# State-space scan: the product with C and the sum over states on GpSimd

### What is the reference?

```python
dA = jnp.exp(soft_clamp(dt[..., None] * A[None, None], -8.0, 8.0, 0.5))
dB = dt[..., None] * B_param[:, :, None, :]
...
def step(h, inp):
    dAt, dBt, xt, Ct = inp
    h = dAt * h + dBt * xt[..., None]
    h_norm = jnp.sqrt(jnp.sum(h * h, axis=(1, 2), keepdims=True))
    scale = jnp.minimum(20.0 / (h_norm + 1e-08), 1.0)
    h = h * scale
    y = jnp.einsum('bdn,bn->bd', h, Ct) + Dp * xt
    return (h, y)
_, ys = jax.lax.scan(step, h0, (dA_t, dB_t, x_t, C_t))
```

### What was edited?

GpSimd multiplies the states by C, in place of VectorE, and then adds the product to the sum, so it has two operations for each state. It reads C from SBUF: ScalarE copies C there from PSUM into one of two halves (c_sb), after the decay of that state. VectorE issues the input product of the next state ahead of the scan of the present one. A scan now waits for GpSimd's product of two states before.

```diff
--- before.py
+++ after.py
@@ -1017,6 +1017,7 @@
 
         sel = k_words[0:96, 6144:8192].bitcast(BF16).rearrange("p (r m) -> p r m", m=P)
         d_a, u_in, h_st, hc = (q_words[:, i * 2048:(i + 1) * 2048].rearrange("p (i t) -> p i t", i=2) for i in range(4))
+        c_sb = k_words[:, 3072:5120].rearrange("p (i t) -> p i t", i=2)
         a_neg, a16 = small[:, 10:12, :], small[:, 12:14, :]
         n_max = small[0:1, 14, 0:B]
 
@@ -1026,10 +1027,10 @@
                 tag + "_prep", "in var_ready stats_ready h_ready ht_full ht_ready raw_full v_ready abs_done l_ready "
                 "xn_ready th_ready dt_done hi_done bc_done d_link a_link a_in a_exp a_done")
             sm = (var_ready, stats_ready, h_ready, ht_full, ht_ready)
-            (bb_full, cb_full, u_done, da_ready, scan_done, sq_ready, sq_used, hc_done, y_added, norm_read, flag_ready,
-             s_link, t_link, y_ready, yt_full, yt_read) = signals(
-                tag, "bb_full cb_full u_done da_ready scan_done sq_ready sq_used hc_done y_added norm_read flag_ready "
-                "s_link t_link y_ready yt_full yt_read")
+            (bb_full, cb_full, u_done, da_ready, scan_done, sq_ready, sq_used, c_copied, hc_done, hc_used, y_added, norm_read,
+             flag_ready, s_link, t_link, y_ready, yt_full, yt_read, b_copied, u_pool) = signals(
+                tag, "bb_full cb_full u_done da_ready scan_done sq_ready sq_used c_copied hc_done hc_used y_added "
+                "norm_read flag_ready s_link t_link y_ready yt_full yt_read b_copied u_pool")
             wdt, wbc, a_log = wq[:, 0, :], wk[:, 0, 0:2 * N_ST], wk[:, 1, 0:N_ST]
             a_f = a_neg.rearrange("p a b -> p (a b)")
             a16_f = a16.rearrange("p a b -> p (a b)")
@@ -1139,14 +1140,13 @@
                             ins = pe.matmul(psum[0:1, 4 + c, :], ones_b[:, :],
                                             sq[:, n % 2, c * CH:(c + 1) * CH], start=n == 0, stop=n == N_ST - 1)
                         ins.then_inc(sq_used, 1)
-
                     for n in range(N_ST):
                         pe.wait_ge(u_done, N_ST * b + n)
                         for c in range(CPB):
                             ins = pe.matmul(psum[:, c, :], sel[0:96, n, :], bc[0:96, ds(b * S + c * CH, CH)],
                                             start=True, stop=True)
                         ins.then_inc(bb_full, 1)
-                        pe.wait_ge(hc_done, N_ST * b + n)
+                        pe.wait_ge(c_copied, N_ST * b + n)
                         for c in range(CPB):
                             ins = pe.matmul(psum[:, 2 + c, :], sel[0:96, N_ST + n, :], bc[0:96, ds(b * S + c * CH, CH)],
                                             start=True, stop=True)
@@ -1172,29 +1172,39 @@
                         settled(act)
                         link(act.activation(d_a[:, n % 2, :], seq(dt, b), ACT.Tanh, scale=a16_f[:, n:n + 1]))
                         act.activation(d_a[:, n % 2, :], d_a[:, n % 2, :], ACT.Exp, scale=16.0).then_inc(da_ready, 1)
+                        act.wait_ge(cb_full, N_ST * b + n + 1)
+                        act.wait_ge(hc_done, N_ST * b + max(n - 1, 0))
+                        act.activation(c_sb[:, n % 2, :].rearrange("p (c t) -> p c t", c=CPB), psum[:, 2:4, :], ACT.Copy)\
+                           .then_inc(c_copied, 1)
                         if n:
                             squares(n - 1)
                     squares(N_ST - 1)
 
             def dve_scan(dve):
+                two = lambda a: a.rearrange("p (c t) -> p c t", c=CPB)
+
+                def inputs(b, n):
+                    i = N_ST * b + n
+                    dve.wait_ge(bb_full, i + 1)
+                    if n >= 2:
+                        dve.wait_ge(scan_done, i - 1)
+                    dve.tensor_tensor(two(u_in[:, n % 2, :]), psum[:, 0:2, :], two(seq(dtx, b)), ALU.mult)\
+                       .then_inc(u_done, 1)
+
                 dve.wait_ge(dt_done, 2 * B)
                 with dve.Fori(0, B) as b:
+                    inputs(b, 0)
                     for n in range(N_ST):
                         i = N_ST * b + n
-                        two = lambda a: a.rearrange("p (c t) -> p c t", c=CPB)
-                        dve.wait_ge(bb_full, i + 1)
-                        dve.tensor_tensor(two(u_in[:, n % 2, :]), psum[:, 0:2, :], two(seq(dtx, b)), ALU.mult)\
-                           .then_inc(u_done, 1)
+                        if n + 1 < N_ST:
+                            inputs(b, n + 1)
                         dve.wait_ge(u_done, i + 1)
                         dve.wait_ge(da_ready, i + 1)
                         dve.wait_ge(sq_ready, N_ST * b + max(n - 1, 0))
+                        dve.wait_ge(hc_done, N_ST * b + max(n - 1, 0))
                         dve.tensor_tensor_scan(h_st[:, n % 2, :], d_a[:, n % 2, :], u_in[:, n % 2, :], 0.0,
                                                ALU.mult, ALU.add).then_inc(scan_done, 1)
-                        dve.wait_ge(scan_done, i + 1)
-                        dve.wait_ge(cb_full, i + 1)
-                        dve.wait_ge(y_added, N_ST * b + max(n - 1, 0))
-                        dve.tensor_tensor(two(hc[:, n % 2, :]), psum[:, 2:4, :], two(h_st[:, n % 2, :]), ALU.mult)\
-                           .then_inc(hc_done, 1)
+                    dve.wait_ge(scan_done, N_ST * (b + 1))
                     dve.wait_ge(sq_used, N_ST * (b + 1))
                     dve.tensor_reduce(small[0:1, 14, ds(b, 1)], psum[0:1, 4:6, :], AX.XY, ALU.max).then_inc(norm_read, 1)
                 dve.wait_ge(norm_read, B)
@@ -1207,13 +1217,19 @@
             def pool_scan(pool):
                 with pool.Fori(0, B) as b:
                     for n in range(N_ST):
-                        pool.wait_ge(hc_done, N_ST * b + n + 1)
+                        i = N_ST * b + n
+                        pool.wait_ge(c_copied, i + 1)
+                        pool.wait_ge(scan_done, i + 1)
+                        settled(pool)
+                        pool.tensor_tensor(hc[:, n % 2, :], c_sb[:, n % 2, :], h_st[:, n % 2, :], ALU.mult)\
+                            .then_inc(hc_done, 1)
+                        pool.wait_ge(hc_done, i + 1)
+                        if n:
+                            pool.wait_ge(y_added, i)
                         settled(pool)
                         if n == 0:
                             ins = pool.tensor_copy(seq(y_t, b), hc[:, 0, :])
                         else:
-                            pool.wait_ge(y_added, N_ST * b + n)
-                            settled(pool)
                             ins = pool.tensor_tensor(seq(y_t, b), seq(y_t, b), hc[:, n % 2, :], ALU.add)
                         ins.then_inc(y_added, 1)
 
```

### Where does the old version spend its time?

The page is one execution under the profiler, slowest core; times in us unless marked ns, Lnnn a source line. Parts: engine busy times, 40 slices in busy tenths (PEclk is TensorE's granted clock), DMA queues, the critical chain, the costliest instruction groups (busy, mean ns, idle before and its releaser), DMA issues.

```text
span 3848.9 us, 54876 instructions
## 1 busy us (share of the span) xinstructions
PE 3139.2 (82%) x17528; PEld 1323.2 (34%) x17528; DVE 2664.3 (69%) x5187; ACT 1682.5 (44%) x2192; POOL 381.5 (10%) x327
## 2 busy tenths in 40 slices
PE   4599999899974444465999998999748999999996
PEld 1133444366641000121444343666521222222224
DVE  7677777255547999886777772555578887878843
ACT  1045555633215555310555555332101666666673
POOL 5100000000001333350000000000040000000001
PEclk8589999999986555575999998999865999999997
DMA  3300110000000000022010000000060011111000
GB/s 86 88 17 17 25 25 17 1 1 0 0 10 0 0 0 0 16 57 78 17 25 25 17 17 1 1 0 1 6 148 19 20 25 30 30 28 30 18 5 26
DMA packets 63563, 89.03 MB, mean 23 GB/s; under 512 B 11240, under 2 KB 38376, under 8 KB 62568
## 3 DMA queue, kind: packets, MB, share of 16 engines
q1 hardware_dynamic: 63320, 85.86, 9.0%
HBM read 59.87 MB, written 22.54 MB: 21 GB/s over the span
## 4 chain that ended last, share of the span: by engine, by line
PE 61%; DVE 22%; issue 9%; POOL 3%; ACT 2%; SPq 1%; DMA 1%; DVEq 0%; POOLq 0%; ACTq 0%
PE psum L394 15%; PE psum L461 13%; PE psum L732 11%; PE psum L488 9%; DVE q_stack L1191 6%; PE psum L721 6%; DVE m_max L526 5%; DVE m_max L528 4%; DVE q_stack L1186 2%; ACT e_t L619 2%; PE psum L397 1%; PE psum L492 1%; PE psum L202 1%; PE psum L427 1%; PE psum L903 1%
## 5 line engine op out<-in xcount | busy, mean ns | idle before, releaser
L619 ACT ACTIVATE e_t<-psum 128x1024 f32<-128x1024 f32 (+3 forms) x1280 | 1105.0, 897 | 711.6 <-PE psum L488 383.2
L394 PE MATMUL psum<-k_stack,q_stack 96*128 96x512 bf16 (+3 forms) x2560 | 883.3, 379 | 181.5 <-DMA k_stack<-k_dram 69.5
L526 DVE TENSOR_REDUCE m_max<-psum 128x1 f32<-128x512 f32 (+3 forms) x1536 | 792.7, 554 | 317.4 <-PE psum L394 173.5
L528 DVE TENSOR_REDUCE m_max<-psum 128x4 f32<-128x512 f32 x1024 | 650.0, 686 | 154.8 <-PE psum L394 147.6
L488 PE MATMUL psum<-q_stack,k_stack 120*128 120x512 bf16 (+4 forms) x2560 | 719.2, 352 | 32.3 <-issue 22.9
L461 PE MATMUL psum<-e_t,v_unit 128*9 128x512 f32 (+3 forms) x5120 | 594.0, 535 | 1.1 <-ACT e_t L619 0.7
L394 PEld LDWEIGHTS psum<-k_stack,q_stack 96*128 96x128 bf16 x2560 | 224.7, 98 | 1019.6 <-DVE m_max L528 450.2
L732 PE MATMUL psum<-h_t,k_stack 128*128 128x512 f32 x1024 | 466.9, 600 | 8.5 <-DVE e_t L820 8.5
L820 DVE TENSOR_TENSOR e_t<-e_t,psum 128x512 f32<-128x512 f32 x256 | 175.4, 688 | 289.6 <-ACT e_t L861 288.1
L861 ACT ACTIVATE e_t<-psum 128x512 f32<-128x512 f32 x256 | 152.0, 597 | 498.5 <-PE psum L732 498.4
L488 PEld LDWEIGHTS psum<-q_stack,k_stack 97*128 97x128 bf16 (+1 forms) x2560 | 242.7, 99 | 235.3 <-ACT e_t L619 72.4
(11 more groups left out here) (164 smaller groups left out, 2497.8 us busy)
## 6 DMA issues: line engine op xcount, KB each, us to landing
q_stack<-q_dram SPq DMA_DIRECT2D x144, 192.0 KB
q_dram<-q_parts SPq DMA_DIRECT2D x120, 128.0 KB, 2.3
k_stack<-k_dram SPq DMA_DIRECT2D x48, 192.0 KB
k_stack<-k_dram SPq DMA_DIRECT2D x96, 48.0 KB
k_stack<-in_w SPq DMA_DIRECT2D x2, 2048.0 KB, 14.5
k_dram<-k_parts SPq DMA_DIRECT2D x24, 128.0 KB
q_stack<-m_t SPq DMA_DIRECT2D x64, 48.0 KB
q_stack<-in_zero_rows SPq DMA_DIRECT2D x3, 768.0 KB
```

Source lines behind the costliest of these rows:

```text
L394: ins = pe.matmul(psum[:, n % 2, 0:w], q_stack[0:SROWS, head, qt * P:(qt + 1) * P], k_stack[0:SROWS, g if causal else head, c * CH:c * CH ...
L526: ins = dve.tensor_reduce(m_max[:, qt, s, c:c + 1], psum[:, n % 2, 0:w], AX.X, ALU.max)
L528: ins = dve.tensor_reduce(m_max[:, qt, s, 4 * c:4 * c + 4], psum[:, n % 2, :].rearrange("p (j k) -> p j k", k=P), AX.X, ALU.max)
L619: act.activation(e_t[:, k % 2, 2 * p:2 * p + 2, off:CH], psum[:, 3 + 2 * p:5 + 2 * p, off:CH], ACT.Exp).then_inc(e_ready, 1)
```

### How long did it take before?

| | value |
|---|---|
| time, median of 3 runs | 3850.11 us (3842.79 to 3851.54) |
| span of the profiled execution | 3848.9 us |
| busy share PE / DVE / ACT / POOL | 82% / 69% / 44% / 10% |
| stretch of the scan states | 1222.0 to 1608.6 us |
| DVE busy, 1222 to 1613 us | 378.12 of 391.00 us |
| ACT, PE and POOL busy in it | 201.88, 187.33 and 145.34 us |
| granted TensorE clock in it | 0.50 of full speed |

### What was expected?

The prediction took scans and two-input GpSimd operations taking turns on one SBUF path as the bound: 6.95 us a step, four sequences adding 54 us, the tail 1 to 3; 3850 + 56 = 3906 us, range 3885 to 3926.

### Did it help?

Slower: a run takes 1.9% more time than it did.

The changed kernel takes 3923.85 us (3922.26 to 3924.85) against 3849.89 us (median of four runs, 3842.79 to 3851.54) before, a ratio of 1.0191, 95% interval 1.0177 to 1.0205: 74 us slower. The forecast was 3906 us with a range of 3885 to 3926, so the time lies 2 us inside its upper end.

A forecast was written before the change was run, and what follows sets the result against it.

The forecast's parts named there:

- the scan and GpSimd take turns: Scan stage: a two-SBUF-operand scan and a two-input GpSimd operation exclude each other; scan 3.61 us beside an addition, 2.29 without.
- one SBUF path: Scan stage: an SBUF access that a scan and a two-input GpSimd operation use in turn, one whole instruction each.
- the product taken from VectorE gives nothing: Middle state: VectorE loses the 1.23 us C product, but a second 2.35 us GpSimd operation joins the shared SBUF path.
- ScalarE's copy of C: Scan stage: copying C from PSUM takes some 1.2 us and fits in ScalarE's idle time.
- The step of 6.95 us: Middle state after the change: scan 2.15, product 2.35, addition 2.35 and handoffs 0.1 us, one after another.
- where the forecast had 54: Four sequences: each about 110 us against 96.6 before, so four times 13.5 us added.
- 64 steps of 6.04 us: Kernel before, four sequences: each step is scan 3.61, C product 1.23, input product 1.22 us on VectorE.
- the input product is hidden: Middle state: the next state's input product, 1.22 us on VectorE, lies behind GpSimd's work and adds nothing to the step.
- The end of the sequences: Per sequence: about 110 us, as GpSimd's backlog fills the 3.4 us between a last product and the next input product.
- The tail: After the last scan: the last GpSimd product and addition add 1 to 3 us.
- The way to the other side: Rival: GpSimd runs freely beside an earlier-started scan; cycle 4.8 us, 60 steps gain 1.2 each, about 3780 us; faster 0.12.

### Why was the prediction right, and what it missed?

**The main cause.** The change made the kernel 1.9% slower (3849.89 to 3923.85 us) because a scan that reads two operands from SBUF and a GpSimd operation with two inputs in SBUF run only one after the other, and the change gives GpSimd a second such operation for each of 64 states. The state's step, from one scan's start to the next, went from 6.04 to 7.23 us. Of the 74 us some 51 are these turns, net of the product that VectorE no longer makes, and 22 come on top because the input product is issued ahead. Moving the scan's one operand to PSUM, with both GpSimd operations kept and the input product right ahead of its scan, gave 3778.02 us and a step of 4.89; the same kernel with that operand in SBUF took 3901.47 us and 6.87. Beside the kernel before in the same session the one is 67 us faster and the other 51 us slower; the 119 us between them are the price of the turns.

**That the scan and GpSimd take turns**, on what the forecast called one SBUF path, was read from the trace before: a scan took 3.61 us beside an addition and 2.29 without one, and ended 2.14 us after the addition. It held, and it held the other way round too, which the trace before could not show: in the kernel after, an addition issued 0.09 us behind a scan took 4.35 us, the 2.20 us that the scan still ran and 2.15 more. The Trainium skill, "SBUF — State Buffer", in the section "SBUF: two separate sides", states it as an exclusive lock for the whole instruction, taken by whoever starts first, for a VectorE operation with two SBUF inputs against a GpSimd operation that reads SBUF. The traces agree: both orders wait (3.61 against 2.29, 4.35 against 2.35 us), and with one of the scan's inputs in PSUM neither does (2.29 and 2.35 us).

**That the product taken from VectorE gives nothing** was right: the forecast's step is the turns alone, and they set it. VectorE lost 1.23 us of work a state and gained more than that in idle time, 187 us ahead of its 64 input products. ScalarE's copy of C, put at 1.2 us, took 1.02 us and held up no middle state: where GpSimd's product waited, it was for the scan.

**The step of 6.95 us** (scan 2.15, product 2.35, addition 2.35, handoffs 0.1) was sized too low in one term: it is 7.23 us, and the handoffs are 0.4 (0.18 from scan to product, 0.23 from product to addition). Over the some 50 middle steps the 0.28 us are 14 us: to the end of the last scan the four sequences cost 68 us more than before (450.7 against 382.7 us from the first input product), where the forecast had 54. The forecast also counted 64 steps of 6.04 us in the kernel before; the first two of each sequence take 4.72 us, as no addition meets the scan yet. That did no harm, since its sum went by whole sequences.

**That the input product is hidden** is the step that failed, and it is why the handoffs show. Its own 1.22 us do lie beside GpSimd's addition (from 1245.89, the addition from 1245.49). But the forecast took the scan as ready when its turn came, and issuing the input product ahead makes it late. The input product of the state after next stands ahead of it in VectorE's order and needs B from TensorE, and TensorE comes to it only behind the norm matmuls of the state just scanned, which wait for ScalarE's square. So, by this chain (square, norm matmuls, B matmuls, input product), the scan is asked for 4.30 us after its predecessor, always behind GpSimd's addition, and the SBUF path lies idle in both of GpSimd's handoffs. With the input product put back ahead of its own scan the scan comes between product and addition, covers the handoffs, the step is 6.87 us and the time 3901.47; with the norm matmuls moved one state later and the input product left ahead, 6.87 us and 3900.61. Either way some 22 of the 74 us go. The forecast of 3906 us is thus near what its own mechanism gives, 3901.47 us; that the measured 3923.85 us still fell within its range, by 2 us, was luck. In the kernel before, the input product ahead by itself cost 101 us (3951.47 us), as there the product with C and the C matmuls stand in that chain too.

**What the chain is not.** It is not what fills the 7.23 us. With GpSimd's addition left out the chain remained, and the step was 6.58 us (3883.05 us): chain 4.30 and scan 2.28. The turns with their handoffs stand 0.65 us above that floor. Each of the two hides most of what the other costs: without the addition 0.65 us a step are won, without the chain 0.36, and without both (3768.02 us, step 4.67) 2.56. The two kernels without the addition were timed once each.

**The end of the sequences** was roughly as forecast: the first sequence takes 112.5 us (1222.73 to 1335.23) and the next two 113.9, where 110 was said, since GpSimd's backlog fills the pause between two sequences. The tail was put at 1 to 3 us. These rows of the kernel after, the last two scans and what follows them, show 4 more than before:

```profile
1668.30 5.11 DVE L1205 TENSOR_TENSOR_SCAN q_stack<-q_stack 128x1024 f32<-128x1024 f32 x2
...
1678.07 2.34 POOL L1224 TENSOR_TENSOR q_stack<-k_stack,q_stack 128x1024 f32<-128x1024 f32 x1
1680.62 2.34 POOL L1233 TENSOR_TENSOR z_sb<-z_sb,q_stack 128x1024 f32 x1 [0.22 <-POOL q_stack L1224]
1683.33 1.28 DVE L1240 SCALAR_TENSOR_TENSOR h_t<-attn_sb,vecs,z_sb 128x1024 f32 x1 [5.98 <-POOL z_sb L1233]
```

The last scan ends at 1673.41 and the next stage's first operation starts 9.9 us later, at 1683.33. Before, it was 5.7 us (1604.74 to 1610.48). GpSimd still had an addition to make, and then the last product and addition.

**The way to the other side** (GpSimd runs freely beside a scan, about 3780 us) did not come: GpSimd's operation waits for a scan that started first. But its time is what the kernel takes, 3778.02 us, once the scan has only one operand in SBUF.

### What carries over to other kernels?

Before work goes from VectorE to GpSimd, count for each step the VectorE operations with two SBUF inputs and the GpSimd operations that read SBUF as if they were on one engine (shown here for a float32 scan against float32 products, additions and copies), and see whether one operand can lie in PSUM instead. When an operation is issued ahead, follow its inputs to the other engines' orders: if the engine that makes them reaches them only behind the result of the present step, the operation ahead delays the step that it was to overlap. And try a suspected limit together with its neighbour: here either cure alone, the addition gone or the chain gone, gave under 0.7 us of 7.2, and both gave 2.6.

### What was not expected of the hardware?

GpSimd's operation, when it is the second to ask, does not stretch in proportion: it takes the scan's remaining time and then 2.15 us, against 2.35 when alone (it took 4.35 or 4.16 us in the kernel after), so some 0.2 us of it seems to be done while it waits; the scan likewise needs 2.14 after the wait against 2.29 alone. This is why the step with the turns back to back, 6.87 us, is less than the three durations alone, 2.29 + 2.35 + 2.35 = 6.99, though one handoff of 0.13 us still shows in it. And a lead of 0.08 us is enough: with the input product put back ahead of its own scan, the scan started at 1278.35 and the addition at 1278.43, the scan took its 2.29 us and the addition waited, and that order stayed for every middle state.

A GpSimd operation with a single input waits as well. In the same run the copy that opens the sum, 1.04 us alone, took 2.99 us where it started 0.13 us behind a scan (scan at 1340.20, copy at 1340.33), and ended 0.83 us after it.
